# A recommendation tower on one core: when GpSimd may begin a tile's gathers, and where TensorE puts the two gram halves

**Profiler page.** How to read it: one execution, slowest core, us unless ns; L and a number is a source line. 1 busy time by engine, 2 the same in 40 slices (tenths; PEclk the granted TensorE clock), 3 DMA queues, 4 the chain that set the end, 5 groups by cost and what they waited for, 6 DMA issues and landing times.

```text
span 701.2 us, 12532 instructions
## 1 busy us (share of the span) xinstructions
PE 383.4 (55%) x5364; PEld 294.9 (42%) x5364; DVE 168.3 (24%) x375; ACT 153.0 (22%) x264; POOL 286.0 (41%) x299
## 2 busy tenths in 40 slices
PE   1550931691845829268193663728638194562587
PEld 0440720571724617146171542616426173441476
DVE  3440910160311502125030330304304050010220
ACT  1240210440302403032030421205012041210343
POOL 6545677027063360723607144170442706335001
PEclk9885875695775958569586785857859587595599
DMA  5456232032011310103102041020310211111100
GB/s 144 131 124 173 70 98 53 11 95 53 12 42 28 102 49 8 51 21 100 49 9 53 22 107 39 18 54 23 99 38 21 52 25 44 28 31 45 26 12 13
DMA packets 29295, 38.06 MB, mean 54 GB/s; under 512 B 8954, under 2 KB 19169, under 8 KB 29244
## 3 DMA queue, kind: packets, MB, share of 16 engines
q0 software_dynamic: 9312, 18.94, 10.6%
q1 hardware_dynamic: 16944, 16.78, 8.9%
q10 hardware_dynamic: 2988, 1.56, 0.8%
HBM read 34.16 MB, written 0.01 MB: 49 GB/s over the span
## 4 chain that ended last, share of the span: by engine, by line
PE 52%; issue 41%; DMA 4%; ACT 2%; SPq 0%; DVE 0%; ACTq 0%; DVEq 0%
PE looked_ps L358 18%; PE gram_ps L384 15%; PE mlp_ps L416 9%; PE turned L370 5%; PE mlp_ps L428 4%; DMA gram<-tbl 3%; ACT embT L560 1%; PE mlp_ps L436 1%; ACT gram L215 1%; SPq L233 0%; DMA z<-gram 0%; ACT staged L553 0%; DVE onehot L479 0%; ACT parts L566 0%; ACT embT L225 0%
## 5 line engine op out<-in xcount | busy, mean ns | idle before, releaser
L335 POOL DMA_INDIRECT rows<-tbl,ids_now x288 | 282.1, 980 | 359.4 <-DVE ids_now L470 252.0
L384 PE MATMUL gram_ps<-embT 128*27 128x27 f32 x4096 | 108.7, 206 | 260.4 <-issue 252.1
L384 PEld LDWEIGHTS gram_ps<-embT 128*27 128x27 f32 x4096 | 75.8, 117 | 299.3 <-issue 298.6
L358 PE MATMUL looked_ps<-onehot,parts 125*128 125x512 f32 x512 | 143.3, 431 | 50.9 <-issue 27.2
L479 DVE TENSOR_SCALAR onehot<-ids_wide,row_number 128x512 fp32r<-128x512 int32 x256 | 106.9, 483 | 149.7 <-PE looked_ps L358 122.2
L215 ACT COPY gram<-gram_ps 27x432 f32<-27x432 f32 x124 | 63.4, 511 | 357.8 <-PE gram_ps L384 331.1
L358 PEld LDWEIGHTS looked_ps<-onehot,parts 125*128 125x128 f32 x512 | 101.3, 207 | 75.7 <-issue 54.1
L225 DVE COPY embT<-turned 128x512 f32<-128x512 f32 (+2 forms) x84 | 49.6, 592 | 339.7 <-PE turned L370 339.5
L416 PE MATMUL mlp_ps<-z,w 126*128 126x256 f32 (+1 forms) x216 | 56.0, 401 | 1.9 <-DMA z<-gram 1.9
L370 PE MATMUL turned<-identity,rows 128*128 128x128 f32 x288 | 53.0, 301 | 2.5 <-issue 2.0
L416 PEld LDWEIGHTS mlp_ps<-z,w 126*128 126x128 f32 x216 | 41.7, 218 | 7.4 <-DMA z<-gram 2.2
(11 more groups left out here) (18 smaller groups left out, 41.0 us busy)
## 6 DMA issues: line engine op xcount, KB each, us to landing
ids_wide<-ids_looked SPq DMA_DIRECT2D x32, 256.0 KB
rows<-tbl,ids_now POOLq DMA_INDIRECT x288
gram<-tbl SPq DMA_DIRECT2D x6, 500.0 KB
bottom<-bottomT SPq DMA_DIRECT2D x8, 128.0 KB
gram<-tbl ACTq DMA_DIRECT2D x2, 500.0 KB
z<-gram SPq DMA_DIRECT2D x7, 78.0 KB
w<-W ACTq DMA_DIRECT2D x1, 512.0 KB
z<-gram SPq DMA_DIRECT2D x7, 69.0 KB
```

The lines of the kernel that those rows point to most:

```text
L335: pool.indirect_dma_start(rows[p][:, GATHERED.index(f), :], None, tables[f - 1], bass.IndirectOffsetOnAxis(ap=ids_now[p][:, f - 1:f], axis=0),
L358: mm = pe.matmul(looked_ps[n % 2][:], parts[0:VROWS, n, part, HALF_CHUNKS * half + c, :], onehot[half][0:VROWS, c, :], start=(half == 0 an ...
L384: mm = pe.matmul(gram_ps[h][QUAD * c:QUAD * c + F, q, :], e, e, start=True, stop=True)
```

**Timings so far.**

| | us |
|---|---|
| time, median of 3 executions | 433.2 (432.52 to 437.21) |
| span of the profiled execution (no other time of it is recorded) | 701.2 |
| PE (TensorE matmul) busy | 383.4 |
| PEld (TensorE weight load) busy | 294.9 |
| POOL (GpSimd) busy, of that the gathers | 286.0, 282.1 |
| DVE (VectorE) busy | 168.3 |
| ACT (ScalarE) busy | 153.0 |
| mean granted TensorE clock, share of full | 0.732 |

**Computes.**

```
e = jnp.stack([tbl_0[ids[:, 0]], ..., tbl_25[ids[:, 25]]], axis=1)        # 2048 x 26 x 128
all_emb = jnp.concatenate([bottom[:, None, :], e], axis=1)                # 2048 x 27 x 128
gram = jnp.einsum('bfd,bgd->bfg', all_emb, all_emb)
z = gram[:, _TRIU_I, _TRIU_J]                                             # 2048 x 351
h = jnp.concatenate([z, bottom], axis=1)                                  # 2048 x 479
h = jnp.maximum(h @ W_top1 + b_top1, 0.0)                                 # 479 -> 512
h = jnp.maximum(h @ W_top2 + b_top2, 0.0)                                 # 512 -> 256
y = h @ W_top3                                                            # 256 -> 1
```

**Change tried.** GpSimd's wait for a tile gains a third condition: the semaphore that counts finished gram halves must show that all earlier tiles have their grams. In both TensorE phases the two gram halves of a tile, which stood one each in the first two steps of the loop, both stand in the first step, ahead of that step's transposes.

```diff
                 if not first:
                     pool.wait_ge(group_turned, NG * (2 * i + p - 1))
                     pool.wait_ge(ids_staged, 2 * i + p - 1)
+
+                    pool.wait_ge(gram_done, HALVES * (2 * i + p))
...
                 for m in range(max(len(halves), NG)):
-                    if k == 0 and m < HALVES:
-                        grams(i - 1, 1, m)
+                    if k == 0 and m == 0:
+                        for h in range(HALVES):
+                            grams(i - 1, 1, h)
                     if m < len(halves):
                         look_up(q, *halves[m])
-                    if k != 0 and m < HALVES:
-                        grams(i - 1, 1, m)
+                    if k != 0 and m == 0:
+                        for h in range(HALVES):
+                            grams(i - 1, 1, h)
                     if m < NG:
                         turn(i, 0, m)
...
                     mm.then_inc(h1_done, 1)
-                    if grams_of is not None and m < HALVES:
-                        grams(grams_of, 0, m)
+                    if grams_of is not None and m == 0:
+                        for h in range(HALVES):
+                            grams(grams_of, 0, h)
                     if turn_of is not None:
                         turn(turn_of, 1, m)
```

**Effect.** Run time went up by 40.9%.

| | before | after |
|---|---|---|
| time, median, us | 432.86 | 616.94 |
| ratio of the times, 95% interval | | 1.409, 1.397 to 1.422 |
| span of the profiled execution, us | 701.2 | 607.3 (its own time: 609.09) |

The kernel became 41% slower, although its profile after is shorter than the profile before. The page after, its span and three lines: busy time of an engine, then groups of instructions with busy time, mean ns of one, and idle time before them with its main releaser.

What follows compares the result with a forecast made beforehand. GpSimd's gathers were taken as the bound: a gather-bound 419 us, plus 122 us of gaps between tiles and 23 us for the third tile's later start, made 564 us; predicted 565 us, range 510 to 620.

Steps and rivals of the forecast that it cites:

- the long idle time in the first profile: TensorE's grams starving 252.1 us in the 701.2 us span: mostly the recording's doing; removing it shortens the profile, hardly the time.
- the mechanism and its place: On GpSimd's chain: a tile's gathers, which overlapped the preceding tile's transposes and grams, now wait for those grams to end.
- the gaps, 122 us predicted: GpSimd's waits between tiles: six gaps of 12 us, one of 5.5 without look-ups, six of 7.5.
- The seven behind a pair's first tile: Landing, last transposes, two look-up halves, staging copy, placing, two gram halves: about 12 us; one without look-ups, 5.5.
- the six behind its second tile: End of the dense layers, at times one look-up half, and the grams: about 7.5 us each.
- the two gram halves at 1.27 us each: Last part of the gap behind a pair's first tile: two gram halves on TensorE, 1.27 us each.
- The landing: Behind a tile's last gather, its rows take 2 us to land, an own estimate.
- waiting may lower TensorE's clock: In the gaps: waiting may also lower TensorE's clock and stretch them; no size given.
- The third tile's start: Its gathers, at 74.83 us, must wait for both first grams, to some 98 us: 23 us more.
- What follows the last gather: The tail of transposes, grams and dense layers behind the gathers: about 25 us.
- The gather-bound base of 419 us: Time before the added waits: the start, 360 us of gathers one tile after another, and the tail.
- The way to the other side: Starving is real in timed executions and gathers faster there, so apart they cost less: about 420 us; chance of faster 0.05.

**Why the prediction was right on the direction and 52 us short.**

**Main cause.** Before the change GpSimd's gathers set the pace. With all else as it was, 28 gathers fewer took 30 us off the 433, and a second profile of the kernel before shows 252 gathers in a row without a pause, 1.31 us apart. The new wait puts landing, transposes and grams of one tile between its gathers and the next tile's: GpSimd waited 199.7 us for grams, where it waited for none. With TensorE's new order kept and the wait alone taken out, the kernel took 435.09 us (ratio 1.003); with the wait kept but put behind ten of the 18 gathers, 474.05. With the wait for the first gram half alone, with the change as it is, and with the look-ups moved ahead of the transposes, GpSimd waits 173.6, 199.7 and 288.7 us for grams, and the span less that wait is 406 to 408 us: between them each further microsecond of wait is one of the time. The kernel before, which has no such wait, has a span of 430.7 us; the first 23 us of the wait are offset by time that it spent elsewhere, as the account shows.

**The account.** From the second profile of before to the profile after, along GpSimd: the third tile's first gather starts at 104.1 instead of 72.8 us (+31.3, though the wait there is 38.9: GpSimd had 7.5 us idle there already); 252 gathers take 317.6 instead of 330.0 us (-12.4: the gathers averaged 0.98 us instead of 1.01, and thirteen of the usual pauses of 0.30 us now count in the gaps); thirteen gaps (+160.7); what follows the last gather, 24.8 instead of 27.9 us (-3.1). The sum is 176.5, the spans differ by 176.6. It explains the profiled execution, which took 609.09 us, 44 of the 52 us above the prediction; what the longer of the other executions, up to 619.63 us, spent more on is in no trace.

**Right: that the long idle time in the first profile was not the timed kernel's.** The prediction held that a time of 433 us has no room for grams starving for 252.1 us. The second profile has a span of 430.7 us and 17.7 us of it. The prediction called this the recording's own doing; that goes too far, since the second recording does not show it. That the profile's span fell, as predicted, therefore says nothing of the change: held against the second profile it rose, from 430.7 to 607.3 us. What slowed that one execution stays open.

**Right: the mechanism and its place.** The gathers of a tile were to lose their overlap with the tile before, the gaps behind a pair's first tile, where two look-up halves stand, to be the longer ones, and the start of the third tile to be late. All three are in the trace, the second on average.

**Mis-sized: the gaps, 122 us predicted, 160.7 measured.** The seven behind a pair's first tile are 13.8 us on average (11.1 predicted), the six behind its second tile 10.7 (7.5). The step that failed is the two gram halves at 1.27 us each, read off one half that ran among other work. Back to back they take 5.05 us in one gap (2.08 of work, 2.32 idle, 0.65 of work). Over the whole execution TensorE is idle for 39.9 us inside the grams after the change, in nineteen stretches; fifteen of these, 31.7 us, lie in the thirteen gaps, and the prediction had them at nothing. The 0.8 us between the grams and the next gather, which it did not name, make another 10 us; the other terms together came out some 3 us shorter than predicted.

What TensorE waits for in these stretches stands among the DMA records of the trace after (queue, kind: transfers, MB, share of the DMA engines):

```profile
q8 instruction: 44, 0.72, 0.5%
```

The 44 transfers bring 16 KB of instructions each and take 0.9 to 1.5 us. Each of the nineteen stretches goes with a transfer of its own: the transfer begins 0.1 to 1.3 us before the stretch, and the stretch ends 1.2 to 2.0 us after the transfer has landed; for the 2.32 us above, the transfer runs from 346.85 to 348.32, and the grams go on at 349.67. So TensorE waits there for its own instructions. This is read from the trace; no run changed the fetching alone. The Trainium skill's page "Runtime: NRT & Kernel Launch", section "Instruction fetch mechanics", says that an engine's instructions are fetched in blocks of 256 while the current one runs, and that the cost of a block's edge is mostly hidden. In a row of these small matmuls the trace disagrees: nineteen of the 44 transfers left TensorE idle for 1.5 to 3.1 us. A pair of halves is 512 matmul and weight-load instructions in about 2.6 us of work.

In one gap behind a second tile, the one that ends at 387.71 us in the profile after, the chain of waits after shows still more:

```profile
376.35 3.12 issue
379.47 1.42 PE gram_ps L386 x79
380.89 1.50 issue
382.39 1.74 PE gram_ps L386 x125
384.13 2.18 issue
386.31 0.59 PE gram_ps L386 x26
```

Here 6.8 of 10.6 us are idle. It is the longest of the six, 14.4 us where the others are 8.7 to 11.3: TensorE's loop begins its second pass here. The second profile of the kernel before, with the halves apart, has 3.81 and 1.36 us idle at the same point, so most of this gap's excess does not come from the halves' new place.

The landing was sized about right: 2 us were predicted behind the last gather, and in the two gaps shown it takes 1.6 and 2.3 us behind it, 2.5 and 3.2 from that gather's start. For the landing, the Trainium skill's page "DMA: Bandwidth & Descriptors", section "Anatomy of one DMA — SWDGE (gpsimd) path", gives 2.0 us plus the bytes over 436 GB/s; that makes an estimate of 2.15 us for 64 KB by that page. The profile's median, from issue to landing, is 2.6 us.

The prediction also held that waiting may lower TensorE's clock and stretch the gaps. In eleven of the thirteen the mean granted clock is 0.92 to 1.00 of the full 2.4 GHz, so there it stretched little. It is 0.71 in the gap that ends at 387.71 and 0.50 (1.2 GHz) in the last one, which took 12.0 us where 5.5 were predicted: 4.1 of them are two idle stretches in the grams, whose work takes 3.8 us where 2.7 is usual in the other gaps.

**Smaller terms, and luck.** The third tile's start was predicted 23 us late and is 31; 6.4 us of its wait are idle time in the grams. What follows the last gather, 25 us predicted, came out at 24.8. The gather-bound base of 419 us was 12 us under the 430.7 us of the second profile, and the gathers, 12.4 us shorter after, make up for it; that these two cancel is luck. So is it that the range held: its upper end, 620 us, is 3 us above the median.

**The way to the other side** was that grams beside gathers starve in timed executions too, so that keeping the two apart pays. It fell: the second profile of the kernel before, whose grams run beside gathers, has 17.7 us of idle time inside them against 39.9 after, and with TensorE's new order but without the wait it is 31.7 us and the time 435 us.

**What to carry to other kernels.**

Before a profile's idle time is attacked, hold its span against the measured times: a span of 701 us for a kernel that takes 433 describes another execution, and the idle time in it may not exist. When one engine's issue already fills the time from end to end, any wait added to it is paid nearly in full (here 177 of 200 us); count what lies between the awaited event and the issue, and place the wait as late as the buffers allow. A group that takes 1.27 us among other work need not take 2.5 us twice in a row: price a dense row from a dense row, and look among the DMA records for the instruction transfers in it.

**What the runs showed of the hardware that was not expected.**

TensorE runs dry in a dense row of small matmuls, whether GpSimd gathers beside it or not: 31.7 us of idle time with gathers beside the back-to-back halves, 39.9 without. In the seven traces other than the first of the kernel before, the grams have 96 idle stretches of over 1 us in which TensorE waits for no other engine; each goes with a 16 KB instruction transfer of its own and ends 1.2 to 2.1 us after it has landed. The same kernel can leave traces of 701.2 and 430.7 us. In the first, grams beside gathers starve for 252.1 us; in the second for 17.7. Its timed executions beside the experiments took 428.8 to 436.5 us, so the first trace is the exception. It has the same 44 instruction transfers but 138 idle stretches of over 1 us in its grams, so these cannot be put down to the transfers; their cause is not known.

The granted TensorE clock fell with the waiting, from 0.893 of full in the second profile of before to 0.792 after and 0.732 with the look-ups moved ahead of the transposes. In the trace after, TensorE was idle for 11.4 us, up to 323.48; the next look-up half took 3.76 us at a granted clock of 0.50 (1.2 GHz), and the one at 328.20 took 2.10 us at 1.00 (2.4 GHz). Here both ran beside gathers, where TensorE is not what the time waits for.
